# Expert feed-forward: weight halves kept in SBUF, and token slices of 128 columns in place of windows of 256

### What is the reference?

```python
x = x + xattn(layernorm(x), ctx, ctx, Wq, Wk, Wv, Wo)      # 16 heads, causal

def ffn(hidden_states, ...):                                # called with layernorm(x)
    logits = x @ W_router                                   # E = 4
    expert_idx = argmax(logits)
    h = gelu(einsum('th,ehi->tei', x, W1) + b1)             # H = 256, I = 1024
    intermediate = einsum('te,tei->ti', one_hot(expert_idx), h)
    return layer_norm(intermediate @ Wo + bo + x, ln_gamma, ln_beta)
x = x + ffn(layernorm(x), ...)
```

### What was edited?

The raw weights of all four experts are loaded and cut once for each chunk c, into eight tiles w1c that stay in SBUF (high and low half side by side, some over memory that the attention has left). The sorted tokens are covered by seven slices of 128 columns: four at the fixed columns 0, 128, 256 and 384, and three that begin at the first token of experts 1, 2 and 3. The first fixed slice always has expert 0, and the last three have experts 1 to 3; the expert of the other three fixed slices is data, so for each step three DMA copies bring their weights from w1c to a ring of three tiles w1p, within SBUF. The slices of a step fill two banks of PSUM (four and three slices), signalled once for each bank. Raw weights of the first two chunks are loaded during the attention; the sorted rows of each half are loaded after other issues than before.

```diff
-    W = 256
-    NW = SQ // W + E - 1
+    W = 128
+    GW = -(-SQ // W)
+    EW = E - 1
+    NW = GW + EW
...
-            def load_w1(i, experts):
-                if i >= RAW:
-                    sp.wait_ge(w1l_done, i - RAW + 1)
-                c = i % IC
-                for j in range(NW):
-                    sp.dma_start(w1f[i % RAW][:, j, :, :], w1[bass.ds(experts[j], 1), :, c * P:(c + 1) * P].rearrange(
-                        "e (k p) i -> p (e k) i", p=P)).then_inc(ld_w1[i % RAW], 16)
+            def load_w1(c):
+                if c >= RAW:
+                    sp.wait_ge(w1l_done, c - RAW + 1)
+                sp.dma_start(w1f[c % RAW][:], w1[:, :, c * P:(c + 1) * P].rearrange("e (k p) i -> p (e k) i", p=P)
+                             ).then_inc(ld_w1[c % RAW], 16)
...
+            def pick_w1(i, experts_of):
+                c, p = i % IC, i % len(w1p)
+                if i < IC:
+                    sp.wait_ge(w1l_done, i + 1)
+                if i >= len(w1p):
+                    sp.wait_ge(h_fill, FILLS * (i - len(w1p) + 1))
+                for j in range(GW - 1):
+                    sp.dma_start(w1p[p][:, j, :, :, :].bitcast(fp32),
+                                 w1c[c][:, bass.ds(experts_of[j], 1), :, :, :].rearrange("p e a k i -> p (e a) k i"
+                                                                                         ).bitcast(fp32)
+                                 ).then_inc(w1p_done[p], 16)
...
+            sp.wait_ge(pre_act, len(PRE))
+            for c in range(RAW):
+                load_w1(c)
             maxima(NG - 2)
             maxima(NG - 1)
             experts_of = window_experts(0)
-            load_w1(0, experts_of)
-            load_w1(1, experts_of)
+            for i in range(2):
+                pick_w1(i, experts_of)
+                load_w1(RAW + i)
             load_sorted(0)
-            load_w1(2, experts_of)
             load_sorted_x1(0)
-            for i in range(3, IC):
-                load_w1(i, experts_of)
+            for i in range(2, IC):
+                pick_w1(i, experts_of)
+                if RAW + i < IC:
+                    load_w1(RAW + i)
+                if i == SORT1_AT - 1:
+                    load_sorted(1)
+                    load_sorted_x1(1)
             experts_of = window_experts(1)
-            load_sorted(1)
-            load_w1(IC, experts_of)
-            load_sorted_x1(1)
-            for i in range(IC + 1, NU2):
-                load_w1(i, experts_of)
+            for i in range(IC, NU2):
+                pick_w1(i, experts_of)
...
-            def cut_w1(i):
+            def cut_w1(c):
...
-                nc.scalar.copy(w1h[i % RW][:], w1f[i % RAW][:]).then_inc(w1h_done, 1)
+                nc.scalar.copy(w1c[c][:, :, 0, :, :], w1f[c % RAW][:]).then_inc(w1h_done, 1)
...
                 gelu(i, starts)
-                if i + RW - 1 < NU2:
-                    cut_w1(i + RW - 1)
+                if i + 2 < IC:
+                    cut_w1(i + 2)
...
-            def cut_low(i):
+            def cut_low(c):
...
             def gelu(i, starts):
+                b, c = i // IC, i % IC
                 for j in range(NW):
-                    act.wait_ge(h_fill, NW * i + j + 1)
+                    act.wait_ge(h_fill, FILLS * i + j // IN_BANK + 1)
                     if i >= 2 and j == 0:
                         act.wait_ge(gl_done, i - 1)
-                    if j:
+                    if j < GW:
+                        nc.scalar.activation(g_ring[:, i % 2, j * W:(j + 1) * W], h_place(i, j), ACT.Gelu,
+                                             bias=b1w[:, b, j, c:c + 1]).then_inc(g_done, 1)
+                    else:
                         act.wait_ge(g_done, NW * i + j)
-                    nc.scalar.activation(g_ring[:, i % 2, bass.ds(starts[j], W)], ps[:, h_bank(i, j), 0:W], ACT.Gelu,
-                                         bias=b1w[:, i // IC, j, i % IC:i % IC + 1]).then_inc(g_done, 1)
+                        nc.scalar.activation(g_ring[:, i % 2, bass.ds(starts[j - GW], W)], h_place(i, j), ACT.Gelu,
+                                             bias=b1T[:, j - GW + 1, c:c + 1]).then_inc(g_done, 1)
...
+            def hidden(i, places):
+                b, c = i // IC, i % IC
...
                 for j in range(NW):
-                    if NW * i + j >= len(H_RING):
-                        pe.wait_ge(g_done, NW * i + j - len(H_RING) + 1)
-                    bank = ps[:, h_bank(i, j), 0:W]
+                    fill = FILLS * i + j // IN_BANK
+                    if j % IN_BANK == 0 and fill >= 3:
+                        pe.wait_ge(g_done, read_until(fill - 2))
+                    w = w1p[i % len(w1p)][:, j - 1] if 0 < j < GW else w1c[c][:, max(0, j - GW + 1)]
+                    cols = slice(j * W, (j + 1) * W) if j < GW else bass.ds(places[j - GW], W)
                     for k in range(KC):
-                        for w, part in ((high, 0), (low, 0), (high, 1)):
-                            last = nc.tensor.matmul(bank, w[:, j, k, :], xsT[b][part][:, k, bass.ds(starts[j], W)],
-                                                    start=(k == 0 and w is high and part == 0),
-                                                    stop=(k == KC - 1 and part == 1))
-                    last.then_inc(h_fill, 1)
+                        for half, part in ((0, 0), (1, 0), (0, 1)):
+                            last = nc.tensor.matmul(h_place(i, j), w[:, half, k, :], xsT[b][part][:, k, cols],
+                                                    start=(k == 0 and half + part == 0),
+                                                    stop=(k == KC - 1 and part == 1), skip_group_check=True)
+                    if j % IN_BANK == IN_BANK - 1 or j == NW - 1:
+                        last.then_inc(h_fill, 1)
```

More of the change, by code:

```diff
@@ L71, in cross_attention_moe_ffn @@
     CUT_W1_AT, LOW_W1_AT = (30, 32), (31, 33)
-    RAW, RW = 3, 3
+    RAW = 2
     SORT1_AT = 6
@@ L101, in cross_attention_moe_ffn @@
         xnT = sb("xnT", [P, B, KC, SQ])
-        WB = NW * KC * P * 4
+        WB = E * KC * P * 4
+        AUGB = 2 * SLOTS * GH * SQ * 2
         ctxT_s = sb("ctxT_s", [P, KC, B, SQ])
@@ L116, in cross_attention_moe_ffn @@
         g_l = over("g_l", [P, 2, SQ], f32r, "early", 4 * XT + 4 * 2 * SQ)
-        srt = [over(f"sorted{b}", [P, QT, ROW], fp32, "aug", b * 2 * (2 * GH * SQ * 2)) for b in range(B)]
-        w1f = [over(f"w1f{i}", [P, NW, KC, P], fp32, "ctxT_s", i * WB) for i in range(2)] + [
-            over("w1f2", [P, NW, KC, P], fp32, "aug", 2 * (2 * GH * SQ * 2) - WB)]
+        srt = [over(f"sorted{b}", [P, QT, ROW], fp32, "aug", b * AUGB // 2) for b in range(B)]
+        w1f = [over(f"w1f{i}", [P, E, KC, P], fp32, "ctxT_s", i * WB) for i in range(RAW)]
         oq = sb("oq", [P, 2, SQ // BK, BK])
         onT = sb("onT", [P, GB // 2, SQ])
[L122 to L125, removed]
+        w1c = [sb(f"w1c{i}", [P, E, 2, KC, P], f32r) for i in range(2)]
+        w1c += [over(f"w1c{2 + i}", [P, E, 2, KC, P], f32r, "pT", i * 2 * WB) for i in range(4)]
+        wo_s = sb("wo_s", [P, IC, D])
+        w1c += [over("w1c6", [P, E, 2, KC, P], f32r, "wo_s"), over("w1c7", [P, E, 2, KC, P], f32r, "xnT")]
+        PB = 2 * (GW - 1) * KC * P * 4
+        w1p = [over("w1p0", [P, GW - 1, 2, KC, P], f32r, "aug", AUGB // 2 - PB),
+               over("w1p1", [P, GW - 1, 2, KC, P], f32r, "aug", AUGB - PB),
+               sb("w1p2", [P, GW - 1, 2, KC, P], f32r)]
         g_ring = sb("g_ring", [P, 2, SP_COLS])
-        wo_h = over("wo_h", [P, IC, D], f32r, "pT", 2 * WB)
+        wo_h = over("wo_h", [P, IC, D], f32r, "pT", 8 * WB)
         wo_l = over("wo_l", [P, IC, D], f32r, "vaug")
-        wo_s = sb("wo_s", [P, IC, D])
         wr_s = sb("wr_s", [P, KC, E])
-        gam, bet, bo_s = (over(n, [P, D], fp32, "ctxT_s", 2 * WB + 4 * i * D) for i, n in enumerate(
+        gam, bet, bo_s = (over(n, [P, D], fp32, "ctxT_s", RAW * WB + 4 * i * D) for i, n in enumerate(
             ("gam", "bet", "bo_s")))
-        b1p = over("b1p", [P, NW, IC, E], fp32, "ctxT_s", 2 * WB + 4 * 3 * D)
+        b1p = over("b1p", [P, GW, IC, E], fp32, "ctxT_s", RAW * WB + 4 * 3 * D)
         mask = sb("mask", [P, SQ], bf16)
@@ L162, in cross_attention_moe_ffn, with h_place, read_until @@
         slot_i = sb("slot_i", [P, B, QT], mybir.dt.int32)
[L163 to L167, removed]
+        grid = sb("grid", [P, GW])
+        passed = sb("passed", [P, B, GW, E - 1])
+        win = sb("win", [P, B, NW])
+        win_i = sb("win_i", [P, B, NW], mybir.dt.int32)
+        picked = sb("picked", [P, B, GW, E])
+        b1w = sb("b1w", [P, B, GW, IC])
         ps = ctx.enter_context(nc.psum_tensor("ps", [P, 8, 512], fp32))
         S0, T0, PO, PM = 0, 3, 6, 7
-        H_RING = (0, 1, 2)
-        def h_bank(i, j):
-            return H_RING[(NW * i + j) % 3]
+        IN_BANK = 512 // W
+        FILLS = -(-NW // IN_BANK)
+        def h_place(i, j):
```

(121 more changed lines are left out.)

### What does the profiler show before the change?

The page is one execution under the profiler, slowest core; times in us unless marked ns, Lnnn a source line. Parts: engine busy times, 40 slices in busy tenths (PEclk is TensorE's granted clock), DMA queues, the critical chain, the costliest instruction groups (busy, mean ns, idle before and its releaser), DMA issues.

```text
span 249.4 us, 4772 instructions
## 1 busy us (share of the span) xinstructions
PE 206.6 (83%) x1535; PEld 148.5 (60%) x1535; DVE 167.3 (67%) x501; ACT 126.6 (51%) x220; POOL 61.8 (25%) x108
## 2 busy tenths in 40 slices
PE   0788999899599997999838598999978899999900
PEld 0333357345253443556323497999978899999800
DVE  2463598998579999793535448869664688745380
ACT  2243633566246554445645287167776566674300
POOL 3664452000300003391520002034000023700063
PEclk9997999999799999999995799799999999999975
DMA  5816577829904130000399800347794333410001
GB/s 173 289 50 186 151 209 194 216 59 251 224 25 126 46 85 0 3 3 1 111 268 288 202 0 11 99 148 220 211 280 116 106 106 106 146 47 0 0 21 63
DMA packets 39328, 30.18 MB, mean 121 GB/s; under 512 B 2985, under 2 KB 37929, under 8 KB 39305
## 3 DMA queue, kind: packets, MB, share of 16 engines
q1 hardware_dynamic: 38104, 26.34, 38.5%
q0 software_dynamic: 1200, 3.55, 4.2%
HBM read 23.49 MB, written 6.30 MB: 119 GB/s over the span
## 4 chain that ended last, share of the span: by engine, by line
PE 50%; DVE 18%; DMA 7%; issue 7%; SPq 7%; ACT 5%; POOL 4%; ACTq 0%; DVEq 0%; POOLq 0%
PE ps L1218 19%; PE ps L1243 7%; DVE ps L750 6%; PE ps L1060 5%; PE ps L1113 4%; DMA aug<-mrow 4%; PE ps L1074 3%; PE ps L1091 3%; DMA sorted<-by_expert 2%; SPq L390 2%; PE ps L1142 2%; POOL rstd L461 2%; DVE rows_s L710 2%; PE ps L1156 2%; PE ps L1048 1%
## 5 line engine op out<-in xcount | busy, mean ns | idle before, releaser
L1218 PE MATMUL ps<-xsT,w1h 128*128 x320 | 63.1, 292 | 4.1 <-issue 4.1
L750 DVE CUSTOM_DVE_ANT_0 ps<-ps,mask 128x512 f32<-128x512 f32 (+3 forms) x128 | 58.5, 523 | 8.6 <-PE ps L1074 8.3
L1218 PEld LDWEIGHTS ps<-xsT,w1h 128*128 128x128 f32 x320 | 52.8, 198 | 4.6 <-issue 4.5
L673 ACT ACTIVATE g_ring<-ps,b1w 128x256 f32 x80 | 38.0, 475 | 30.5 <-PE ps L1218 29.1
L1218 PE MATMUL ps<-xsT,w1l 128*128 x160 | 46.4, 290 | 0.0
L648 ACT ACTIVATE pT<-ps 128x512 f32<-128x512 f32 x32 | 19.1, 597 | 35.5 <-PE ps L1097 35.4
L1091 PE MATMUL ps<-aug 98*128 98x512 bf16 (+3 forms) x128 | 29.1, 304 | 3.3 <-DMA aug<-mrow 2.8
L1218 PEld LDWEIGHTS ps<-xsT,w1l 128*128 128x128 f32 x160 | 31.8, 199 | 0.0
L1074 PE MATMUL ps<-aug 96*128 96x512 bf16 (+3 forms) x128 | 27.4, 304 | 3.1 <-DVE mmax L750 2.9
L1113 PE MATMUL ps<-pT,vaug 128*32 128x512 f32 (+3 forms) x256 | 24.9, 484 | 4.9 <-ACT pT L650 4.6
L457 POOL TENSOR_SCALAR veps<-mv 128x1 f32<-128x1 f32 (+1 forms) x18 | 4.8, 264 | 89.4 <-DVE mv L989 57.2
(11 more groups left out here) (117 smaller groups left out, 317.6 us busy)
## 6 DMA issues: line engine op xcount, KB each, us to landing
w1f<-in_w SPq DMA_DIRECT2D x80, 128.0 KB, 3.2
parts_scratch<-split SPq DMA_DIRECT2D x24, 128.0 KB
aug<-parts_scratch SPq DMA_DIRECT2D x16, 192.0 KB, 3.2
aug<-parts_scratch SPq DMA_DIRECT2D x16, 128.0 KB, 3.3
sorted<-by_expert SPq DMA_DIRECT2D x2, 514.0 KB, 6.0
rows_s<-in_x SPq DMA_DIRECT2D x2, 512.0 KB, 6.1
ctxT_s<-in_ctxT SPq DMA_DIRECT2D x2, 512.0 KB, 8.5
aug<-parts_scratch SPq DMA_DIRECT2D x16, 64.0 KB, 3.4
```

Source lines behind the costliest of these rows:

```text
L673: nc.scalar.activation(g_ring[:, i % 2, bass.ds(starts[j], W)], ps[:, h_bank(i, j), 0:W], ACT.Gelu, bias=b1w[:, i // IC, j, i % IC:i % IC ...
L750: last = nc.vector.tensor_tensor_reduce(out=scores, in0=scores, in1=mask[:, SQ - S_LEN[qt]:SQ], scale=1.0, scalar=NEG, op0=ALU.add, op1=AL ...
L1218: last = nc.tensor.matmul(bank, w[:, j, k, :], xsT[b][part][:, k, bass.ds(starts[j], W)], start=(k == 0 and w is high and part == 0), stop ...
```

### How long did it take before?

| what | value |
|---|---|
| median of three runs | 252.41 us (250.15 to 252.61) |
| the profiled execution's own time | 251.38 us |
| its span in the trace | 249.4 us |
| TensorE busy (matmul) | 206.6 us, 83% |
| weight loads of TensorE | 148.5 us, 60%, 1535 of them |
| VectorE busy | 167.3 us, 67% |
| ScalarE busy | 126.6 us, 51% |
| GpSimd busy | 61.8 us, 25% |
| DMA | 30.18 MB, mean 121 GB/s |

### Faster or slower?

Slower: a run takes 13.5% more time than it did.

| | before | after |
|---|---|---|
| median | 251.49 us | 286.18 us (284.16 to 290.55) |
| ratio | | 1.1355, 95% interval 1.1249 to 1.1461 |
| profiled execution's own time, its span | 251.38, 249.4 us | 284.16, 282.4 us |
| TensorE busy, weight loads | 206.6 us, 1535 | 231.9 us, 1727 |
| VectorE busy | 167.3 us | 152.4 us |

The medians of before differ from table to table because each is taken over the runs of that comparison. VectorE and ScalarE have less to do, as the change meant; TensorE has more.

The account below looks back on a forecast made before the run. TensorE was taken to bound the kernel from the router's result on, weight loads setting the pace. 252.4 + 20 (steps) + 3 (later sorted rows, last gelus) - 3 (fewer casts) = 272 us, 8 in 10 between 259 and 281.

Parts of the forecast that it names:

- sixteen steps at the full clock: Feed-forward steps: 42 matmuls in place of 30 add 1.1 to 1.4 us per step, 17 to 23 us over sixteen.
- start of the first step: Attention's tail: the load of the sorted rows queues behind the second cut and some 2.5 MB of copies; 2 us lost.
- from the end of the last hidden step to the end: Last step: it waits for three gelus in a row; 1 us lost.
- waits on casts and loads, net: Cutting weights once halves casts and subtractions, removing waits of 1.26 and 1.41 us; about 3 us back at most.
- The pace of the steps: Hidden layer: the weight load sets the pace, 111 to 119 ns per matmul, so 42 take 4.66 to 5.00 us.
- the sum took the whole path at the full clock: Whole kernel: the sum 252.4 + 20 + 3 - 3 = 272 us had no term for a lower clock.
- The rival, a load hidden under half-width matmuls at some 60 ns: Hidden layer: about 60 ns per matmul, steps near 4 us in the second half, kernel about 243 us; faster given 0.13.

### Why the forecast had the sign and the cause right and the size too small

The kernel took 286.18 us where 272 had been forecast and 251.49 had stood before. A step is one of the sixteen rounds of the hidden layer and the output product, and the full clock of TensorE is a granted clock of 1.00 (2.4 GHz), half clock one of 0.50.

The main cause is the pace of weight loads, with 18.2 of the 33.0 us between the two profiled spans. In these traces a matmul on 32-bit fp32r operands with 128x128 weights never followed the one before it in less than about 110 ns at the full clock: 128 columns cost 110 ns where 256 cost 119. The change turned 30 such matmuls per step into 42, and a step at the full clock went from 3.57 to 4.64 us in the hidden layer. With the slices set back to 256 columns alone the kernel took 255.16 us; with 35 of the 42 matmuls cut to 64 columns a step at the full clock stayed at 4.62 us; with the operands in bf16 it fell to 2.37 us. These runs show that columns do not set the 110 ns and that the 32-bit type does. That it is the load, and not some other cost of a matmul on this type, is argued; a row of the changed kernel's attention points to it, where 16 matmuls on 32-bit operands with only 128x32 weights come within 0.86 us, though each of them fills only 32 of the output's 128 rows:

```profile
125.44 0.86 PE L1139 MATMUL ps<-pT,vaug 128*32 128x256 f32 x16
```

The Trainium skill, TensorE: Matmul & The Clock Gate, section LDWEIGHTS (loading the stationary operand), gives the load as the number of columns over 1.2, in ns, which is 107 for 128 columns. At the full clock the distance from load to load agrees (110 ns), though a load's own record is longer (192 ns in the median); at half clock it does not, with 210 ns for the same load under 64 columns, and the measurement decides. The same page, section Weight-path perf modes — Fast Weight Load (FWL) and DoubleRow, says that a faster load is on for 128 weights whose type is not FP32; 56 ns with bf16 against 110 with fp32r fits that, but no run here shows the load's mode itself.

Where the 33.0 us between the two profiled spans (249.4 and 282.4) went is read from the two chains of waits. The rows of the kernel before from which the terms start (start us, us, what; L1218 is its hidden layer, L1243 its output product):

```profile
140.68 5.34 PE ps L1218 x30
...
229.94 3.60 PE ps L1218 x30
233.54 2.34 PE ps L1243 x18
```

And the stretch of its first step (from and to, length, busy time and records of PE, PEld, DVE, ACT and POOL, granted clock, DMA share, GB/s):

```profile
140.60:146.00 5.40, 5.32 (x31) 5.33 (x32) 0.00 (x0) 3.14 (x5) 0.00 (x0) 0.68 0.19 49
```

| term | forecast | measured |
|---|---|---|
| sixteen steps at the full clock, (4.64 - 3.57) + (1.48 - 1.41) each | 17 to 23 | 18.2 |
| start of the first step (140.68 to 145.54) | 2 | 4.9 |
| longer at half clock, in the first steps and the small jobs between them | not in the sum | 8.7 |
| from the end of the last hidden step to the end (15.9 to 16.8) | 1 | 0.9 |
| waits on casts and loads, net | -3 | 0.3, the remainder |

The forecast added 20 us, 13 less than the 33.0: the half clock is 8.7 of them, the waits 3.3, the later start 2.9, and the steps gave 1.8 back.

- **The pace of the steps: right.** The forecast read 111 ns per matmul from the router's matmuls, which move only 4 columns and still come no faster than their loads; 110 were measured. 42 of them are 4.64 us, at the lower end of the forecast: 17.1 us over sixteen steps. The other 1.1 us of the 18.2 are the output product's, which the forecast left as it was.
- **Two microseconds lost at the start, by the forecast: too small.** The load of the sorted rows stood behind two rounds of copies and raw loads; it was asked for at 134.77 us in place of 129.22, and the first step started at 145.54 us in place of 140.68. With that load alone moved ahead of the copies the first step started at 137.08 us and the kernel took 278.85 us, 7.3 us less in the median.
- **The step of the reasoning that failed: the sum took the whole path at the full clock.** The first step ran at a granted clock of 0.50 and took 9.19 us, where the kernel before took 5.34 us in a stretch of 0.68; the fifth ran partly at 0.50 and took 7.05 us. Adding what these steps and the small jobs beside them exceed their full-clock times, less the same excess before, gives the 8.7 us. The clock itself says the same: from the first step to the last it stood at half for about 24.5 us, and for about 7 us before, read in windows of 0.25 us; half of the difference, an estimate, is 8.8.
- **Why the clock stayed low: the narrow fp32r slices take part, the rest is open.** TensorE had waited before both slow steps, for the sorted rows ahead of the first and for 2.3 us ahead of the fifth, but TensorE had waited in the kernel before too (2.66 us right ahead of its first step), and the wait alone does not explain it: with the load of the sorted rows moved ahead, TensorE waited 1.5 us for them in place of 11.0 (and 2.2 us in place of 0.9 right ahead of the step), and the first step was still at 0.53. With slices of 256 columns, before and with only their width set back, the clock came back inside the first step (stretches of 0.68 and 0.69). In the three kernels with narrower fp32r slices (the changed one, the one with that load moved, the one with 64 columns) it came back fourteen times from the first step to the last, each time during or within 1 us behind matmuls of 256 columns, and never later in a narrow step. With bf16 slices of 128 columns it came back inside a step that had begun at 0.50. Each of these kernels was looked at in one execution, and no run was made for the clock alone.
- **About 3 us back from fewer casts, by the forecast: not seen in the end.** VectorE lost 14.9 us of busy time and ScalarE 13.2, and the waits of before, on a cast of 1.26 us at 184 us and an idle 1.41 us at 192.7 us, are gone. A new wait took their place: the fifth step's weights had to be cut, then copied from 183.43 us on, and TensorE stood from 186.0 to 188.33 us.
- **The rival, a load hidden under half-width matmuls at some 60 ns: wrong for this type, right for another.** With bf16 operands it is what happened, 56 ns each and one run of 246.86 us.

### What carries over to other kernels?

Count weight loads, not columns, when matmuls on 32-bit operands get narrower: find a matmul in the trace that moves next to no columns under weights of the same size and width of type, and take the distance between its loads as the floor (here 111 ns, and 110 measured). Covering less ground with narrower tiles pays only while the tile's columns take longer than that floor; here 256 columns, at 119 ns, already sat close to it. Read the granted clock of the stages that begin behind a wait before adding steps up at the full clock (8.7 us here). And a load that starts a stage belongs ahead of bulk copies in its queue, even of copies that the same stage needs soon (7.3 us here).

### What was not expected of the hardware?

- TensorE ran at its lower clock while busy without a gap: in the kernel with mostly 64 columns under each load the granted clock was 0.59 over 170 us, of which it was busy 167. The clock came back just behind the output product's matmuls of 256 columns (1.00 from 260 us on, where 12 of them had ended at 259.26) and fell again in the narrow ones (0.50 at 264 us). In the changed kernel, with 128 columns under the same loads, the steady stretch from 218 us on stood at 1.00. Taking columns away made that kernel 50 us longer, in one run (335.73 against 286.18).
- The pace of loads of 32-bit weights follows the clock: one every 110 ns at the full one, one every 210 ns at half, under the same 64 columns (42 matmuls in 4.62 and in 8.80 us).
